# A decoder layer on one core: the five engines' step lists and the PSUM banks laid out anew

## The diff under test

All five strings are replaced: the same steps, in another order, and TensorE's with other banks. In the new strings the stage of a load, of a spread of steps or of a row load is one number (`lx1` is `lx0.1`). In GpSimd's program `rms_scale` gets one wait. The operations and their operands are as before. The diff, cut to the stretches that the text speaks of:

```diff
 SP_ORDER
-lw0.0 lw0.1 lw0.2 lw0.3 bi lw1.0 lw1.1 lw1.2 lw1.3 lc0 lw2.0 lw2.1 lw2.2 lw2.3 lx0.1 sm lg0 lw3 lg1 sk0.0.0.0
+lw0.0 lw0.1 lw0.3 lw1.3 lw0.2 lw1.0 lw1.1 lw2.3 lw1.2 lw2.0 lc0 lw2.2 lw2.1 bi lw3 lx1 sm lg0 lg1 sk0.0.0.1 sk0.0.0.0
...
 PE_ORDER
-qp qk0.0.0@0 qk0.0.1@1 qk0.0.2@2 qk0.0.3@3 va0.0.0@4 va0.0.1@5 cp0.0@6 cp0.1@7 mx0.0.0.0@0 bv@1 mx0.0.0.1@2
-mx0.0.0.2@3 mx0.0.1.0@4 mx0.0.1.1@5 mx0.0.1.2@6 en0.0@7 qk0.1.0@0 mx0.0.2.0@1 qk0.1.1@2 nm0.0.0@3 va0.1.0@7
-mx0.0.2.1@4 mx0.0.2.2@5 mx0.0.3.0@6 mx0.0.3.1@1 mx0.0.3.2@0 qk0.1.2@3 qk0.1.3@2 va0.1.1@4 st0.0.0.0@5 mx0.1.0.0@6
...
-st0.1.2.2@0 qk1.0.3@3 mx1.0.0.0@5 en0.3@4 pv0.1.1.0@6 pv0.1.1.1@6 pv0.1.1.2@6 pv0.1.1.3@6 st0.1.2.3@0 st0.1.2.4@7
...
-tx3.1.1@5 xm3.1.0@1 xm3.1.1@3 gg3.0.6@7 gg3.0.7@2 uu3.0.6@0 uu3.0.7@5 dn3.0.1.0@6 dn3.0.0.1@4 dn3.0.1.1@6 tq3.1.0@1
-dn3.0.0.2@4 tq3.1.1@3 ib3.1@7 dn3.0.1.2@6 gg3.1.0@2 uu3.1.0@0 gg3.1.1@5 uu3.1.1@1 dn3.0.0.3@4 dn3.0.1.3@6 gg3.1.2@3
...
+qp qk0.0.3@3 qk0.0.1@1 qk0.0.0@0 qk0.0.2@2 va0.0.0@4 va0.0.1@2 cp0.0@4 cp0.1@3 bv@2 en0.0@3 mx0.0.0.0@4 en0.2@2
+mx0.0.1.0@1 en0.1@0 mx0.0.0.2@5 mx0.0.1.1@4 mx0.0.0.1@6 qk0.1.0@3 qk0.1.1@5 mx0.0.3.2@4 mx0.0.3.0@3 mx0.0.2.0@1
+mx0.0.1.2@6 qk0.1.3@0 nm0.0.0@6 mx0.0.2.1@5 qk0.1.2@1 mx0.0.2.2@6 va0.1.0@5 mx0.0.3.1@3 va0.1.1@6 st0.0.0.0@3
+mx0.1.0.0@4 st0.0.0.1@0 st0.0.1.0@5 st0.0.1.1@1 st0.0.0.2@7 mx0.1.0.3@3 mx0.1.0.2@4 mx0.1.0.6@0 mx0.1.0.5@6
...
+qk1.0.3@4 ta0.1@7 st0.1.2.4@2 en0.3@3 st0.1.3.1@5 st0.1.2.0@6 pv0.1.1.0@4 pv0.1.1.1@4 to0.0.0@7 pv0.1.1.2@4
+pv0.1.1.3@4 mx1.0.0.0@2 st0.1.2.6@3 to0.0.1@1 st0.1.2.3@6 st0.1.3.2@2 op0.0.0@7 op0.0.1@6 tx0.0.0@3 pv0.1.2.0@2
...
+dn3.0.0.2@2 gg3.0.6@1 xm3.1.1@5 uu3.0.7@7 uu3.0.6@0 dn3.0.1.0@5 dn3.0.1.1@5 tq3.1.0@7 dn3.0.1.2@5 dn3.0.0.3@2 ib7@7
+tq3.1.1@0 dn3.0.1.3@5 gg3.1.1@0 gg3.1.0@2 uu3.1.4@5 uu3.1.2@7 uu3.1.0@1 gg3.1.7@2 uu3.1.1@4 gg3.1.2@0 gg3.1.6@1
...
 ACT_ORDER
-sx0.1.1.5 sx0.1.1.6 st0.1.2.0 st0.1.2.1 sx0.1.2.2 ta0.1 hi0.1.1.1 hi0.1.1.4 hi0.1.2.0 hi0.1.2.1 ov0.1.0 qk1.0.2
-qk1.0.3 en0.3 sx0.1.2.3 st0.1.2.4 to0.0.0 st0.1.3.0 st0.1.3.1 to0.0.1 sx0.1.2.5 sx0.1.2.6 sx0.1.3.2 hi0.1.2.4
+sx0.1.1.6 qk1.0.2 sx0.1.2.2 ov0.1.0 hi0.1.1.1 qk1.0.3 ta0.1 hi0.1.1.4 st0.1.2.0 st0.1.2.1 st0.1.2.4 en0.3 hi0.1.2.0
...
             def rms_scale(s, t):
                 tile = 2 * (s % 2) + t
                 root = rstd[:, 1, tile:tile + 1]
+                wait(pool, ln_rstd[1], s, t + 1)
                 pool.tensor_scalar(mv[:, 2, tile, 1:2], mv[:, 1, tile, 1:2], root, root, ALU.mult, ALU.mult)\
                     .then_inc(ln_var[2].sem, 1)
                 inverse_root(2, s, t)
```

More of the change, by code:

```diff
@@ new lines @@
+sk0.0.0.3 sk0.0.0.2 sk0.0.1.0 sk0.0.1.2 sk0.0.1.3 sk0.0.1.1 lx2 lg2 lr0 lg3 lr1 sk0.1.0.3 sk0.1.0.2 sh0.0.0 sk0.1.0.0
+sk0.1.0.1 lg4 lg5 lx3 sh0.0.1 lg6 sk0.1.1.0 sk0.1.1.1 sk0.1.1.2 sk0.1.1.3 sh0.1.0 lg7 lg8 sh0.1.1 sk1.0.0.2 sk1.0.0.1
+sk1.0.0.0 sk1.0.0.3 lg9 lc1 sk1.0.1.2 sk1.0.1.3 sk1.0.1.0 sk1.0.1.1 lg11 lg10 lx4 sh1.0.0 sk1.1.0.3 sk1.1.0.0
+sk1.1.0.2 sk1.1.0.1 sh1.0.1 sk1.1.1.2 sk1.1.1.3 sk1.1.1.1 sk1.1.1.0 sh1.1.0 zn0.0.0 lc2 zn0.0.1 lr2 sh1.1.1 lx5
+sk2.0.0.0 zn0.1.0 sk2.0.0.3 sk2.0.0.2 sk2.0.0.1 sk2.0.1.3 zn0.1.1 sk2.0.1.1 sk2.0.1.2 lr3 sk2.0.1.0 lx6 sh2.0.0
@@ L111 @@
+sh2.0.1 sk2.1.0.0 sk2.1.0.3 sk2.1.0.2 sk2.1.0.1 sk2.1.1.0 sk2.1.1.1 sk2.1.1.3 sk2.1.1.2 sh2.1.0 zn1.0.0 zn1.0.1 lr4
+lc3 lx7 sh2.1.1 zn1.1.0 sk3.0.0.3 sk3.0.0.1 sk3.0.0.0 sk3.0.0.2 zn1.1.1 lr5 sh3.0.0 sk3.0.1.1 sk3.0.1.0 sk3.0.1.2
+sk3.0.1.3 sk3.1.0.0 sk3.1.0.1 sk3.1.0.2 sk3.1.0.3 sh3.0.1 sk3.1.1.3 sk3.1.1.0 sk3.1.1.2 sk3.1.1.1 zn2.0.0 sh3.1.0
+zn2.0.1 lr6 sh3.1.1 zn2.1.0 zn2.1.1 lr7 zn3.0.0 zn3.0.1 zn3.1.0 zn3.1.1
 """
 PE_ORDER = """
[L114 removed]
@@ L185 @@
-op3.0.1@3 mx3.1.3.5@5 st3.1.0.5@6 mx3.1.3.6@7 st3.1.0.6@4 mx3.1.3.7@2 st3.1.1.0@1 tx3.0.0@0 pv3.1.0.0@5 gg2.1.6@1
-pv3.1.0.1@5 gg2.1.7@6 xm3.0.0@0 st3.1.1.1@4 st3.1.1.2@1 pv3.1.0.2@5 uu2.1.6@7 nm3.1.1@6 pv3.1.0.3@5 st3.1.1.3@4
-st3.1.1.4@2 uu2.1.7@0 st3.1.1.5@1 st3.1.1.6@7 pv3.1.1.0@6 dn2.1.0.0@2 pv3.1.1.1@6 dn2.1.1.0@4 st3.1.2.0@0 tx3.0.1@5
-st3.1.2.1@1 st3.1.2.2@3 pv3.1.1.2@6 pv3.1.1.3@6 st3.1.2.3@7 st3.1.2.4@0 st3.1.2.5@1 dn2.1.0.1@2 tq3.0.0@5 xm3.0.1@0
-st3.1.2.6@3 st3.1.3.0@6 pv3.1.2.0@5 pv3.1.2.1@5 st3.1.3.1@7 st3.1.3.2@6 dn2.1.1.1@4 pv3.1.2.2@5 pv3.1.2.3@5
@@ new lines @@
+mx1.0.3.1@6 gg0.0.0@0 uu0.0.1@2 uu0.0.0@6 nm1.0.1@7 gg0.0.1@4 xm0.1.0@5 mx1.1.0.1@7 xm0.1.1@6 mx1.1.0.3@2 gg0.0.4@5
+gg0.0.2@6 st1.0.0.0@4 mx1.1.0.6@0 mx1.1.0.0@1 qk1.1.2@3 mx1.1.0.2@6 gg0.0.3@7 cp1.1@1 cp1.0@4 mx1.1.0.4@2 uu0.0.2@6
+mx1.1.0.7@3 uu0.0.3@7 st1.0.0.1@2 uu0.0.4@6 gg0.0.5@4 mx1.1.0.5@7 uu0.0.5@2 en1.0@1 en1.1@7 mx1.1.1.0@0 qk1.1.3@3
+mx1.1.1.2@1 dn0.0.0.0@0 st1.0.1.1@5 st1.0.1.0@7 st1.0.0.2@4 dn0.0.0.1@0 gg0.0.6@2 mx1.1.1.1@7 mx1.1.1.3@4 st1.0.1.2@6
+gg0.0.7@5 ib1@7 uu0.0.6@3 ta1.0@4 mx1.1.1.6@6 mx1.1.1.4@1 dn0.0.0.2@0 pv1.0.0.0@2 pv1.0.0.1@2 pv1.0.0.2@2 pv1.0.0.3@2
@@ new lines @@
+mx1.1.1.7@5 ta1.1@7 mx1.1.1.5@3 dn0.0.1.0@1 pv1.0.1.0@3 pv1.0.1.1@3 pv1.0.1.2@3 pv1.0.1.3@3 st1.0.2.0@6 st1.0.2.1@2
+nm1.1.0@5 uu0.0.7@4 mx1.1.2.1@6 mx1.1.2.0@7 st1.0.3.0@3 en1.2@2 mx1.1.2.6@4 dn0.0.1.1@1 tq0.1.1@6 en1.3@5 mx1.1.2.2@2
+st1.0.2.2@7 dn0.0.1.2@1 ta1.2@5 mx1.1.2.5@3 mx1.1.2.3@2 tq0.1.0@7 dn0.0.0.3@0 ta1.3@5 pv1.0.2.0@7 mx1.1.2.4@2
+gg0.1.0@6 uu0.1.0@0 pv1.0.2.1@7 gg0.1.1@2 gg0.1.2@3 uu0.1.2@4 pv1.0.2.2@7 pv1.0.2.3@7 mx1.1.3.0@5 dn0.0.1.3@1
+mx1.1.2.7@2 st1.0.3.2@7 uu0.1.1@6 va1.1.0@2 st1.0.3.1@1 gg0.1.3@6 uu0.1.3@5 mx1.1.3.1@2 mx1.1.3.5@1 va1.1.1@0
@@ new lines @@
+mx1.1.3.2@4 mx1.1.3.6@6 mx1.1.3.7@5 st1.1.0.0@2 mx1.1.3.3@3 pv1.0.3.0@7 pv1.0.3.1@7 pv1.0.3.2@7 pv1.0.3.3@7
+mx1.1.3.4@4 st1.1.0.1@0 st1.1.0.6@2 gg0.1.5@3 st1.1.0.5@4 st1.1.0.2@0 dn0.1.0.0@1 nm1.1.1@5 st1.1.0.3@6 to1.0.1@7
+to1.0.0@0 qk2.0.0@5 gg0.1.4@4 st1.1.1.2@2 st1.1.0.4@6 op1.0.0@0 op1.0.1@2 tx1.0.0@4 st1.1.1.6@0 st1.1.1.4@3
+pv1.1.0.0@5 pv1.1.0.1@5 pv1.1.0.2@5 pv1.1.0.3@5 tx1.0.1@2 st1.1.1.1@4 st1.1.1.5@6 uu0.1.5@7 uu0.1.4@5 st1.1.1.0@2
+dn0.1.0.1@1 gg0.1.7@7 st1.1.1.3@4 uu0.1.6@2 dn0.1.1.0@3 dn0.1.0.2@1 st1.1.3.1@6 st1.1.2.2@0 gg0.1.6@4 pv1.1.1.0@5
@@ new lines @@
+pv1.1.1.1@5 dn0.1.1.1@3 st1.1.2.0@0 st1.1.3.6@4 pv1.1.1.2@5 pv1.1.1.3@5 st1.1.2.1@0 st1.1.2.3@2 qk2.0.2@7 uu0.1.7@2
+st1.1.3.3@5 st1.1.2.4@0 dn0.1.1.2@3 st1.1.3.0@0 dn0.1.0.3@1 st1.1.2.5@6 qk2.0.1@0 st1.1.2.6@6 qk2.0.3@1 pv1.1.2.0@6
+pv1.1.2.1@6 pv1.1.2.2@6 pv1.1.2.3@6 st1.1.3.5@7 st1.1.3.2@0 st1.1.3.4@2 dn0.1.1.3@3 xm1.0.0@6 mx2.0.0.1@5 pv1.1.3.0@3
+va2.0.0@7 mx2.0.0.0@4 mx2.0.0.2@6 mx2.0.1.2@2 mx2.0.1.0@0 pv1.1.3.1@3 pv1.1.3.2@3 pv1.1.3.3@3 mx2.0.1.1@5 va2.0.1@4
+mx2.0.3.1@7 mx2.0.2.1@0 to1.1.0@3 to1.1.1@6 xm1.0.1@5 mx2.0.2.0@3 nm2.0.0@2 mx2.0.3.0@4 op1.1.1@6 mx2.0.2.2@3
@@ new lines @@
+op1.1.0@2 st2.0.1.1@4 st2.0.1.0@3 mx2.0.3.2@7 st2.0.0.1@0 qk2.1.0@5 tx1.1.1@7 nm2.0.1@6 qk2.1.1@2 st2.0.0.0@6
+st2.0.0.2@5 qk2.1.3@1 tq1.0.0@5 tx1.1.0@3 qk2.1.2@2 mx2.1.0.0@4 xm1.1.0@7 mx2.1.0.1@2 xm1.1.1@4 mx2.1.0.5@7
+st2.0.1.2@2 mx2.1.1.0@1 tq1.0.1@3 mx2.1.0.4@5 mx2.1.0.2@4 mx2.1.0.6@2 ib2@0 mx2.1.0.3@6 uu1.0.0@3 gg1.0.1@0 gg1.0.0@6
+st2.0.2.0@7 mx2.1.0.7@5 st2.0.2.1@4 uu1.0.2@2 cp2.0@7 cp2.1@5 mx2.1.1.1@1 uu1.0.1@3 mx2.1.1.3@0 mx2.1.1.2@1
+st2.0.2.2@6 uu1.0.3@4 mx2.1.1.4@6 gg1.0.2@3 en2.0@5 st2.0.3.0@1 gg1.0.3@0 st2.0.3.1@1 pv2.0.0.0@7 pv2.0.0.1@7
@@ new lines @@
+pv2.0.0.2@7 pv2.0.0.3@7 dn1.0.1.0@6 gg1.0.4@1 mx2.1.1.5@2 mx2.1.1.6@3 mx2.1.1.7@7 en2.1@5 ta2.0@0 dn1.0.0.0@2
+st2.0.3.2@4 en2.2@3 mx2.1.2.1@0 gg1.0.5@5 nm2.1.0@4 dn1.0.0.1@2 ta2.1@4 dn1.0.1.1@6 uu1.0.4@4 mx2.1.2.3@5 uu1.0.5@1
+mx2.1.2.0@3 gg1.0.6@7 mx2.1.2.2@4 uu1.0.6@1 mx2.1.2.4@3 gg1.0.7@0 dn1.0.1.2@6 mx2.1.2.6@5 uu1.0.7@4 st2.1.0.0@3
+en2.3@7 mx2.1.2.5@1 dn1.0.0.2@2 st2.1.0.2@4 pv2.0.1.0@0 mx2.1.3.0@3 pv2.0.1.1@0 pv2.0.1.2@0 tq1.1.0@1 mx2.1.2.7@7
+pv2.0.1.3@0 pv2.0.2.0@5 dn1.0.0.3@2 mx2.1.3.4@1 pv2.0.2.1@5 pv2.0.2.2@5 pv2.0.2.3@5 mx2.1.3.3@0 dn1.0.1.3@6
@@ new lines @@
+pv2.0.3.0@3 pv2.0.3.1@3 pv2.0.3.2@3 mx2.1.3.1@5 st2.1.0.1@4 va2.1.0@7 mx2.1.3.2@6 ib3@5 tq1.1.1@4 ta2.2@2 pv2.0.3.3@3
+st2.1.0.3@5 st2.1.0.4@6 gg1.1.0@4 uu1.1.0@0 gg1.1.1@1 to2.0.1@5 to2.0.0@3 gg1.1.2@6 uu1.1.1@2 va2.1.1@4 mx2.1.3.6@0
+st2.1.0.5@2 mx2.1.3.5@1 gg1.1.3@5 uu1.1.3@7 st2.1.1.0@0 ta2.3@1 mx2.1.3.7@2 st2.1.1.1@3 pv2.1.0.0@4 pv2.1.0.1@4
+pv2.1.0.2@4 nm2.1.1@2 st2.1.0.6@3 op2.0.0@0 pv2.1.0.3@4 st2.1.1.3@3 uu1.1.2@5 tx2.0.0@0 st2.1.1.2@6 gg1.1.4@1
+uu1.1.4@2 op2.0.1@0 st2.1.2.1@3 st2.1.2.3@6 dn1.1.0.0@7 tx2.0.1@0 st2.1.1.5@5 st2.1.1.4@4 uu1.1.5@1 gg1.1.5@2
@@ new lines @@
+xm2.0.1@0 st2.1.2.6@2 pv2.1.1.0@5 pv2.1.1.1@5 st2.1.1.6@1 xm2.0.0@4 st2.1.2.0@1 pv2.1.1.2@5 pv2.1.1.3@5 st2.1.2.2@1
+st2.1.2.5@4 st2.1.3.2@3 dn1.1.0.1@7 st2.1.3.3@0 dn1.1.0.2@7 gg1.1.6@6 st2.1.2.4@4 st2.1.3.0@5 st2.1.3.1@2 gg1.1.7@1
+dn1.1.1.0@4 dn1.1.1.1@4 pv2.1.2.0@2 pv2.1.2.1@2 uu1.1.6@5 pv2.1.2.2@2 pv2.1.2.3@2 st2.1.3.4@6 uu1.1.7@1 dn1.1.1.2@4
+tq2.0.0@6 st2.1.3.6@5 qk3.0.1@1 ib4@6 dn1.1.0.3@7 tq2.0.1@6 st2.1.3.5@2 qk3.0.0@0 uu2.0.1@2 gg2.0.2@5 uu2.0.0@6
+gg2.0.0@7 gg2.0.1@0 gg2.0.3@1 gg2.0.5@3 uu2.0.3@7 qk3.0.2@6 pv2.1.3.0@2 pv2.1.3.1@2 mx3.0.0.0@0 pv2.1.3.2@2
@@ new lines @@
```

(65 more changed lines are left out.)

318 lines of the change are left out of this document (105 added, 213 removed).

## The program it belongs to

```python
x = _layernorm(x + attn(x, Wq, bq, Wk, bk, Wv, bv, Wo, bo))    # causal, 16 heads of 32
x = _layernorm(x + xattn(x, ctx, Wq, bq, Wk, bk))              # softmax(query . key), x @ attention.T
xq = activation_quant(rms_norm(x))
p = silu(xq @ sign(W_g).T) * (xq @ sign(W_u).T)                # 2048 hidden
x = _layernorm(x + p @ sign(W_d).T)
```

## The kernel as it stood

| | before |
|---|---|
| time, median of three runs | 647.17 us (646.59 to 647.51) |
| span of the profiled execution | 649.9 us |
| TensorE busy | 610.3 us (94%) |
| VectorE busy | 527.2 us (81%) |
| ScalarE busy | 417.9 us (64%) |
| GpSimd busy | 340.8 us (52%) |

### Its profile

The page is one execution under the profiler, slowest core; times in us unless marked ns, Lnnn a source line. Parts: engine busy times, 40 slices in busy tenths (PEclk is TensorE's granted clock), DMA queues, the critical chain, the costliest instruction groups (busy, mean ns, idle before and its releaser), DMA issues.

```text
span 649.9 us, 14332 instructions
## 1 busy us (share of the span) xinstructions
PE 610.3 (94%) x5356; PEld 417.1 (64%) x5356; DVE 527.2 (81%) x1376; ACT 417.9 (64%) x789; POOL 340.8 (52%) x472
## 2 busy tenths in 40 slices
...
DMA packets 31461, 45.63 MB, mean 70 GB/s; under 512 B 5664, under 2 KB 22560, under 8 KB 29856
## 3 DMA queue, kind: packets, MB, share of 16 engines
...
## 4 chain that ended last, share of the span: by engine, by line
PE 62%; DVE 11%; ACT 6%; issue 4%; SPq 1%; POOL 1%; DMA 1%; POOLq 0%; ACTq 0%; DVEq 0%
PE ps_b L672 20%; PE ps_b L840 15%; PE ps_b L855 14%; PE ps_b L767 4%; PE ps_b L746 3%; PE ps_b L776 2%; DVE ps_b L1118 1%; PE ps_b L729 1%; ACT ph L949 1%; PE ps_b L725 1%; SPq L634 1%; ACT ps_b L950 1%; DVE qk L1100 1%; ACT p L936 1%; DVE dg L1211 1%
## 5 line engine op out<-in xcount | busy, mean ns | idle before, releaser
L1118 DVE CUSTOM_DVE_ANT_0 ps_b<-ps_b,future 128x256 f32<-128x256 f32 (+3 forms) x256 | 118.9, 515 | 17.7 <-PE ps_b L725 11.3
L1319 POOL TENSOR_TENSOR ph<-p,ph 128x512 f16<-128x512 f32 x96 | 110.3, 1165 | 42.2 <-ACT ph L873 41.5
L840 PE MATMUL ps_b<-xqT,sg 128*128 128x256 f16 x1024 | 124.3, 275 | 3.8 <-ACT xqT L873 2.4
L855 PE MATMUL ps_b<-sd,hp 128*128 128x512 fp8e4 x512 | 119.1, 379 | 0.0
L1315 POOL TENSOR_TENSOR hp<-gt,hp 128x512 f16<-128x512 f32 x64 | 74.1, 1164 | 82.7 <-ACT hp L873 82.7
L840 PEld LDWEIGHTS ps_b<-xqT,sg 128*128 128x128 fp8e4 x1024 | 99.4, 98 | 22.5 <-issue 4.1
L1277 POOL TENSOR_SCALAR_AFFINE_SELECT p<-p 128x256 f32<-128x256 f32 (+1 forms) x96 | 46.5, 494 | 77.8 <-ACT p L936 77.0
L672 PE MATMUL ps_b<-xhl,wh 128*128 128x256 f16 x480 | 82.4, 273 | 0.0
L855 PEld LDWEIGHTS ps_b<-sd,hp 128*128 128x128 f16 x512 | 48.7, 98 | 51.1 <-POOL hp L1315 0.3
L1028 ACT ACTIVATE gt<-gt 128x512 f32<-128x512 f32 x64 | 40.1, 629 | 47.0 <-DVE gt L1226 46.9
L936 ACT ACTIVATE p<-ps_b 128x512 f32<-128x512 f32 x96 | 54.2, 598 | 19.3 <-PE ps_b L746 18.5
...
## 6 DMA issues: line engine op xcount, KB each, us to landing
...
```

What stands on the lines that cost most here:

```text
L840: ins = pe.matmul(ps[:, a * HALF:(a + 1) * HALF], sg[:, ("gg", "uu").index(name), c, ht * P:(ht + 1) * P], xqT[:, c, :], start=c == 0, sto ...
L855: ins = pe.matmul(ps[:, :], hp[:, (UNITS * s + n) % HP_SLOTS, h, a, t * P:(t + 1) * P], sd[:, ht, :], start=ht == h == 0, stop=ht == HT - ...
L1118: ins = dve.tensor_tensor_reduce(scores, scores, future[:, S - width:S], 1.0, -3e38, ALU.add, ALU.max, tops[:, g // 2, j:j + 1, g % 2, qt ...
L1319: pool.tensor_tensor(out_, in_, hi, ALU.subtract).then_inc(signal, 1)
```

## On the chip

The edit hardly moved the run time (-0.49%).

| | before | after |
|---|---|---|
| median of 20 runs | 647.29 us (644.15 to 651.63) | 644.31 us (642.96 to 646.64) |
| after over before | | 0.9951 (95% interval 0.9938 to 0.9964) |
| span of the profiled execution | 649.9 us | 641.8 us |
| TensorE busy | 610.3 us | 610.5 us (95%) |
| VectorE busy | 527.2 us | 522.9 us (81%) |

The kernel is 0.49% faster, about 3 us. The profiled execution of before was the slowest of its 20 runs (651.63 us), that of after an ordinary one (643.53 us), so the two traces lie 8.1 us apart where the medians lie 3.0 apart: a trace here tells where time goes, the medians tell how much.

A forecast was written before the change was run, and what follows sets the result against it. The prediction took TensorE to bound the kernel (busy 610.3 of 649.9 us); 7.5 us won less 3 us of costs gave about 4.5 us gain, so 642.7 us, range 631 to 655 us.

The forecast's parts named there:

- Only idle time and clock can be won: Whole kernel: reordering the same steps can win only TensorE's 39.6 us idle and time lost to the lowered clock.
- The wait between 56 and 73 us: First sequence: a second value projection behind the last query projection fills 2.6 us of the 4.1 us wait for stacks.
- The clock: The 8 us up to 73 us: a clock held up would return up to 2.4 us.
- The 3.0 us at the second sequence's first block maximum: Behind its last query projection: scores, weighted sums, a flip of heads and earlier ScalarE copies take most of 3.0 us.
- The start: Kernel start: weight pieces loaded out of order, two pieces ahead of lw0.2, cost an estimated 1 us.
- The end: Near the end, xm3.1.1 to tq3.1.1: two up units and four down parts, about 8.7 us, leave some 2 us idle.
- The stages behind the first sequence: Between first sequence and end: no gain or loss counted; the last stage stays bound by TensorE, same products reordered.
- The feared way to the slower side: Every sequence: shuffled block maxima keep VectorE waiting and hold up banks, 1 to 3 us each, ending near 653 us; slower 0.31.
- The added wait in GpSimd's program: GpSimd: costs nothing, since the step setting the value has already waited and the helper omits a repeated wait.

## Looking back

### Why the prediction was right in its sum and wrong in its cause

Forecast were 642.7 us and a gain of 4.5 us; measured were 644.31 us and 3.0 us. The direction and the range hold. That the sum came near is luck: the gain between 56 and 73 us came by another mechanism than the one counted, the 2 us that the end was to cost did not occur, and a loss of about 3 us behind the first sequence was not counted at all.

**The main cause.** The largest part of the gain comes from one pair of 4 KB transfers in SyncE's queue, and from the scores that wait for them. Before, the second set of shift rows of the first sequence was ready near 59 us, but stood in SyncE's list behind a stack of queries and keys that waited 8.0 us for exponentials, and left at 66.7 us. TensorE idled 4.06 us for that stack and another 2.19 us for the shift rows. With these rows ahead of the stack, and the scores they free ahead of the block maxima that wait for the stack, the kernel before took 0.50% less (medians 644.78 and 648.36 us), as much as the whole change; with the rows alone put ahead it took 0.34% less. With the rows put back behind the stack in the kernel after, TensorE waited 6.35 us for them and the kernel took 650.43 us, 0.37% more than the kernel before: the whole gain was lost.

**The net gain is a larger gain less a loss.** With the new lists up to the first sequence's last output projection (some 131 us) and the old ones behind, the kernel takes 0.94% less than before; with the new lists throughout 0.49% less; the intervals of the two ratios (0.9874 to 0.9937 and 0.9938 to 0.9964) just miss each other. So what is new behind the first sequence costs an estimated 0.45%, 2.9 us.

**Only idle time and clock can be won.** Between the traces of before and after, the whole difference is idle time: TensorE's busy time is 610.3 us before and 610.5 after.

**The wait between 56 and 73 us.** The place was right, the mechanism wrong. The prediction laid the 4.1 us wait for stacked rows to the first block maxima behind the projections, and filled it with a value projection worth 2.6 us. The wait stood before the block maxima of the second pair of head groups (`mx0.1.2.0`), which began at 64.8 us, 14 us after the projections' end; in the new kernel both value projections are over by 54.1 us and fill nothing there. The prediction read TensorE's list and the waits that ended on TensorE, and did not look at what SyncE's queue stood behind; the reordering of that list is what paid.

**The clock.** Up to 2.4 us were counted on a clock held up from 65 to 73 us. The granted clock rose only from 0.50 to 0.77 there, and fell from 0.70 to 0.64 in the 9 us ahead of it, so the term was too large. The clock does weigh in single traces: in that of the kernel before with the shift rows and scores put ahead, TensorE's busy time over the same products is 605.7 us, not 610.3, and the granted clock from 105 to 114 us is 1.00, not 0.68. How much of that the order brings, and how much differs from one execution to the next, is not shown.

**The 3.0 us at the second sequence's first block maximum.** Scores, weighted sums and a flip of heads put ahead of it were to take most of this wait. It became 1.4 us, so about half went. But the kernel before with the shift rows and scores put ahead kept this wait of 3.0 us and still won 0.50%, so it isn't the main cause of the gain. The new lists for the first sequence alone win 0.94%; that interval (0.9874 to 0.9937) overlaps a little with that of the 0.50% (0.9930 to 0.9970), and how much of the difference, if there is one, belongs to this wait and how much to the earlier loads and projections stays open.

**The start.** An estimated 1 us was counted for weight pieces out of order; no row stood behind its size. TensorE's first products start 0.8 us earlier (6.5 us of waiting, not 7.3), and it has a new wait of 2.2 us for the cross-attention weights near 26 us; whether the order of the pieces causes that wait was not shown.

**The end.** Some 2 us idle were forecast between the last cross product and the last flip of quantised rows, since only 8.7 us of work would stand where 11.4 us had passed (598.94 to 610.32). The 8.7 us are right, though the 3.49 us that they were worked out from are of 32 products and enter by half. No idle time came. The chain of waits near the end of the kernel after:

```profile
594.31 2.59 PE ps_b L672 x12
596.90 1.75 PE ps_b L840 x16
598.64 3.45 PE ps_b L855 x16
602.10 0.22 PE ps_b L822 x4
602.32 3.45 PE ps_b L855 x16
605.77 0.22 PE ps_b L830 x2
605.99 0.22 PE ps_b L822 x4
```

From the cross product's end at 596.90 to the flip at 605.99 us TensorE works without a gap. The 11.4 us before were no fixed latency: the chain there ran through VectorE's gate steps of two units (L1226 and L1231), which stood behind the cross product's sum in its old list and stand ahead of it in the new.

**The stages behind the first sequence were put at nothing.** The prediction said that the last stage stays bound by TensorE and counted neither gain nor loss between the first sequence and the end. That step failed: from 390 to 585 us TensorE idles 6.31 us where it idled 2.72, and 2.8 of the 6.31 us are two waits before the spread of quantisation steps, where one of 0.8 us stood. With the old lists for the first sequence and the new ones behind, the kernel takes 0.53% more than before; of this a wait of 1.5 us arises only where the two lists are joined.

**The feared way to the slower side** was that TensorE's shuffled block maxima keep VectorE, which takes them in the old order, waiting, and so hold up banks, 1 to 3 us in each sequence. VectorE's idle time before its block maxima (L1118) is 14.4 us after and 17.7 us before. TensorE's waits for VectorE's block maxima did grow, but only from 2.4 us before to 4.1 us over the whole kernel.

**The added wait in GpSimd's program** was forecast to cost nothing. It wasn't run by itself; in the trace of the kernel after GpSimd has no idle time before any of the 16 operations that stand behind it (L1309).
